# Dense stage of a two-layer graph network: tanh, product and state of a GRU unit moved ahead of the next unit's operations in the order of ScalarE and VectorE

**Profile.** How to read it: one execution, slowest core, us unless ns; L and a number is a source line. 1 busy time by engine, 2 the same in 40 slices (tenths; PEclk the granted TensorE clock), 3 DMA queues, 4 the chain that set the end, 5 groups by cost and what they waited for, 6 DMA issues and landing times. The chain is left out here.

```text
span 2696.3 us, 36503 instructions
## 1 busy us (share of the span) xinstructions
PE 2251.5 (84%) x7534; PEld 1230.1 (46%) x7534; DVE 1810.9 (67%) x3162; ACT 1360.2 (50%) x2429; POOL 1666.9 (62%) x1678
## 2 busy tenths in 40 slices
PE   6999999999999999999935555549996998688886
PEld 2444444444444444444423333326663665454544
DVE  4666565666666566566537777759995998566664
ACT  5766676776677677667612322215452444122222
POOL 3335665565666556565267777747765774666775
PEclk9999999999999999999966666669998999888888
DMA  3445554444434444444234434412221222111211
GB/s 118 128 120 114 110 130 121 119 129 118 123 116 132 119 121 127 119 124 118 89 88 115 117 109 114 114 44 54 56 54 37 61 56 51 41 43 47 50 48 43
DMA packets 263787, 251.74 MB, mean 93 GB/s; under 512 B 67112, under 2 KB 203329, under 8 KB 263738
## 3 DMA queue, kind: packets, MB, share of 16 engines
q1 hardware_dynamic: 203490, 206.22, 27.1%
q0 software_dynamic: 59200, 44.60, 7.6%
q10 hardware_dynamic: 1048, 0.40, 0.1%
HBM read 84.79 MB, written 166.80 MB: 93 GB/s over the span
## 5 line engine op out<-in xcount | busy, mean ns | idle before, releaser
L1439 PE MATMUL bank<-arena,Whh 128*128 128x500 f32 x1800 | 862.7, 600 | 46.4 <-DVE arena L981 29.8
L730 POOL TENSOR_TENSOR arena<-arena 128x500 f32<-128x500 f32 x300 | 373.4, 1245 | 484.1 <-ACT arena L1239 480.7
L1439 PEld LDWEIGHTS bank<-arena,Whh 128*128 128x128 f32 x1800 | 304.0, 191 | 430.6 <-DVE arena L981 243.2
L824 POOL DMA_INDIRECT work<-h_rows,row_stage x300 | 399.3, 1331 | 139.8 <-POOL row_stage L821 69.9
L966 DVE SCALAR_TENSOR_TENSOR bank<-bank,bias_h,arena 128x500 f32<-128x500 f32 x300 | 224.1, 747 | 334.4 <-PE bank L1439 294.3
L777 POOL DMA_INDIRECT arena<-h_rows,row_stage x200 | 255.5, 1278 | 94.4 <-issue 48.5
L1545 PE MATMUL bank<-work,Wet 128*128 128x500 f32 x600 | 274.4, 602 | 24.5 <-DVE work L1112 24.5
L1234 ACT ACTIVATE arena<-bank,bias_g 128x500 f32<-128x500 f32 x300 | 203.8, 679 | 144.1 <-PE bank L1439 144.1
L977 DVE SCALAR_TENSOR_TENSOR bank<-arena,bank 128x500 f32<-128x500 f32 x300 | 202.9, 676 | 40.4 <-ACT bank L1220 38.0
L1413 PEld LDWEIGHTS bank<-ident,arena 128*125 128x125 f32 x1200 | 174.4, 188 | 117.9 <-issue 116.6
L1239 ACT ACTIVATE arena<-bank,bias_g 128x500 f32<-128x500 f32 x300 | 204.4, 681 | 37.6 <-PE bank L1439 33.2
(11 more groups left out here) (183 smaller groups left out, 4106.3 us busy)
## 6 DMA issues: line engine op xcount, KB each, us to landing
h_rows<-arena SPq DMA_DIRECT2D x100, 448.0 KB
h_rows<-arena SPq DMA_DIRECT2D x200, 224.0 KB
arena<-in_x SPq DMA_DIRECT2D x100, 224.0 KB
out<-arena SPq DMA_DIRECT2D x100, 224.0 KB
h_rows<-work SPq DMA_DIRECT2D x75, 224.0 KB
work<-slot_type SPq DMA_DIRECT2D x25, 250.0 KB, 4.2
work<-slot_dst SPq DMA_DIRECT2D x24, 250.5 KB, 3.5
h_rows<-zero_rows SPq DMA_DIRECT2D x25, 224.0 KB
```

The costliest lines, as they stand in the source:

```text
L730: p.tensor_tensor(Keep[:, l % 2, :], Zg[:, l % 2, :], Fd[:, par * LANES + l, :] if s == 0 else Hd[:, l, :], ALU.mult).then_inc(d_keep, 1)
L824: p.indirect_dma_start(HG[:, b, j * D:(j + 1) * D], None, h_rows[t], bass.IndirectOffsetOnAxis(ap=row_stage[:, b, 0, j:j + 1], axis=0),).t ...
L1439: m.matmul(banks[3 * b + k][:, 0:T], Whh[:, k, :], state, start=True, stop=True).then_inc(d_mm, 1)
```

**Timings so far.**

| | before |
|---|---|
| median of 3 runs | 2696.99 us |
| the profiled execution, its own time | 2698.1 us |
| its span in the profile | 2696.3 us |
| dense stage | the first 1350 us or so, 52.6 us for a group |
| busy in 700 to 1000 us: TensorE, ScalarE, VectorE, GpSimd | 285, 213, 186, 186 of 300 us |
| TensorE's granted clock in 700 to 1000 us | 1.00 (full speed, 2.4 GHz) |
| DMA share in 700 to 1000 us | 0.43 |

**Reference program.**

```python
h = jnp.maximum(_layernorm(x), 0.0)
x = x + attention(h, edges)                  # 0 for a node that no edge ends in
h = features = jnp.maximum(_layernorm(x), 0.0)
for _ in range(3):                           # STEPS
    a = segment_sum(message(h, etypes, src), dst, N)   # 0 for a node that no edge ends in
    gi = a @ W_ih.T + b_ih
    gh = h @ W_hh.T + b_hh
    r = sigmoid(ir + hr); z = sigmoid(iz + hz)
    n = tanh(in_ + r * hn)
    h = (1.0 - z) * n + z * h
gate = sigmoid(concat([h, features]) @ i_w.T + i_b)
x = x + gate * (h @ j_w.T + j_b)
```

**Change tried.**

`finish_unit` (take and state, on VectorE) of unit q-1 stood behind `m` of unit q; now that of unit q itself stands at the end of unit q, behind the residual or the statistics that the unit may have. `tanh_of` of unit q-1 stood behind the two sigmoids of unit q on ScalarE; now that of unit q stands there. The calls behind the last unit go. The operations and their number stay the same.

```diff
@@ VectorE, group @@
                             residual(g - 1, 1 - par, LANES - 1)
                         if STATS_AT <= s * LANES + l < STATS_AT + LANES and not last:
                             dense_stats(g + 1, 1 - par, s * LANES + l - STATS_AT)
-                finish_unit(g, par, STEPS - 1, LANES - 1)
+                        finish_unit(g, par, s, l)
                 for l in range(LANES):
@@ VectorE, dense_unit @@
                 v.scalar_tensor_tensor(out=banks[3 * b + 2][:, 0:T], in0=banks[3 * b + 2][:, 0:T], scalar=bias_h[:, 2:3],
                                        in1=Rg[:, b, :], op0=ALU.add, op1=ALU.mult).then_inc(d_m, 1)
-                if q >= 1:
-                    finish_unit(g, par, (q - 1) // LANES, (q - 1) % LANES)
@@ ScalarE, dense_unit @@
                 a.activation(Zg[:, b, :], banks[3 * b + 1][:, 0:T], ACT.Sigmoid, bias=bias_g[:, 1:2]).then_inc(d_z, 1)
-                if q >= 1:
-                    tanh_of(g, (q - 1) // LANES, (q - 1) % LANES)
+                tanh_of(g, s, l)
@@ ScalarE, group @@
                         if s == STEPS - 1 and l >= 2 and not last:
                             feature_copy(g + 1, 1 - par, l - 2)
-                tanh_of(g, STEPS - 1, LANES - 1)
                 for l in range(LANES):
```

**Effect.** Change in run time: +3.2%.

The changed kernel takes 2785.05 us (median of 4 runs, 2783.70 to 2788.43) against 2698.11 us for the kernel before on the same chip: 1.032 times, with a 95% interval of 1.030 to 1.034. It is slower by 87 us, near the forecast 2782 us.

What follows compares the result with a forecast made beforehand. Per dense group, a loop over units bounds units 0 to 7 and busy ScalarE bounds units 8 to 11. A later transpose, +3.7 us in 23 or 24 groups, adds 85 us: 2782 us, range 2735 to 2840.

Steps and rivals of the forecast that it cites:

- The loop of units 0 to 7 opens: Dense stage, units 0 to 7: state no longer waits for the next unit's m; TensorE about 3.4 us sooner, at most 4.4.
- The keep of unit 7 ends about 28.7 us into the group: GpSimd's keep, behind the reciprocal deviation, holds state, m and tanh (2.2 us); first norm near 30.9 us instead of 28.9.
- Units 9 to 11 lose 0.4 to 0.6 us each: ScalarE waits for m (0.75 us) with only the second sigmoid as filler: about 1.7 us on the 13.7.
- The sum: TensorE's transpose starts at 46.4 us instead of 42.7, +3.7 us in each of 23 or 24 groups: +85 us, 2782 us.
- The other side: ScalarE regains its waits and TensorE keeps 3.4 us per group over 24 groups: 2615 us; faster was given 0.08.

**Why the prediction was right, and where its terms were off.**

The main cause of the 87 us: in units 8 to 11, where ScalarE also norms the next group and has no time to spare, the new order makes it stand still until m of the same unit is there, above all in unit 8, where m (VectorE's n bank plus bias, times r) stands behind the state of unit 7, which waits for GpSimd's keep. ScalarE waited 0.0 us ahead of the tanh before and 189.3 of 900 us after. With ScalarE's norm put ahead of the tanh, so that it fills this wait, the changed kernel took 2701.99 us instead of 2785.05, though VectorE still waited 3.10 us per group for the keep. The new order in units 7 to 11 alone took 2794.71 us, and in units 0 to 6 alone 2671.75 us, against 2698 to 2699 us for the kernel before.

Point by point:

- *The loop of units 0 to 7 opens; TensorE gains about 3.4 us there.* Right in kind, a little too large: unit 8 began 23.28 us into the group instead of 25.86, a gain of 2.6 us, and 22.86 us into the groups from 780 us on, a gain of 3.0. With units 7 to 11 left in the old order the kernel gained 27 us. In the changed kernel most of it is lost again, because ScalarE's first norm follows the keep of unit 7 and not TensorE; about 10 us are left, the difference between 2794.71 us without the new order in units 0 to 6 and 2785.05 with it.
- *The keep of unit 7 ends about 28.7 us into the group, and state, m, tanh and the first norm follow, at 30.9 instead of 28.9.* Right: the keep ended at 28.50 us and the norm began at 30.54 (28.88 before); from 780 us on it was 28.07 and 30.12. Proof that this chain matters only in the new order: with GpSimd's pow (2.94 us, the slow step of the reciprocal deviation) left out, the changed kernel took 2704.07 us and the kernel before 2696.52, a gain of 81 us in one and about 2 in the other. The Trainium skill says, in "TensorE: Matmul & The Clock Gate", section "Architectural detail: the array is 16× 32×32, not 1× 128×128", that ScalarE and VectorE take their instructions strictly in order; the trace agrees, as r of unit 8 was written at 748.3 us and TensorE had turned to unit 9 at 748.34, yet m ran at 751.73, right behind the state of unit 7.
- *Units 9 to 11 lose 0.4 to 0.6 us each, 1.7 in all.* The size was off. Without the clock a unit loses 0.37 us (4.07 from norm to norm instead of 3.70): the tanh began 0.92 us behind the start of the second sigmoid instead of 0.56. Of this 0.25 is idle time; the rest, 0.1, is an overlap that the wait undoes, as the sigmoid takes 0.67 us and the tanh had begun 0.56 us behind its start. That makes 1.1 us in all.
- *Not forecast: TensorE's clock.* In units 9 and 10 its granted clock fell from 1.00 to 0.50, behind two waits of TensorE, one for the state of unit 7 that the keep held and one for ScalarE's copy. The tanh of unit 10 waited 1.65 us in a group where the fall was long and 0.67 where it was short, against 0.25 in units 9 and 11; what it waited above 0.25 us adds up to about 15 of the 87 us over the 24 groups. The loss does not hang on it: with the new order in units 7 to 11 alone the clock stood at 1.00 from 970 to 1270 us, and a group still took 56.3 us instead of 52.48 (56.8 where the clock fell). The same page of the Trainium skill, section "What's actually happening", gives TensorE's clock two levels, 1.2 and 2.4 GHz, set by how busy the engine has been recently; the trace agrees on the levels, with 0.50 and 1.00.
- *The sum: +3.7 us in each of 23 or 24 groups, 2782 us.* The measured 2785.05 us lies this near in part by luck. In the ten groups from 780 us on a group lost 2.7 us where the fall of the clock was short and 4.0 where it was long, 2.9 on average instead of 3.7: the first norm began 1.2 us later than before instead of 2.0, units 9 to 11 cost 1.1 instead of 1.7, and the clock added the rest. By 24 such groups the loss would be about 70 us, as an estimate. The nine groups between 255 and 779 us lost 4.9 us each on average. In part that is a term the forecast did not have: VectorE waited 7.2 us for the next group's rows between 370 and 690 us, which it never did there before, and unit 8 began about as much later there, all groups taken together. For the two groups between 255 and 382 us, which lost 7 us each, the cause stays open in part. The gain of units 0 to 7 entered the sum only through the keep of unit 7, which ended 1.1 to 1.5 us earlier than before.
- *The other side, TensorE keeping the gain, 2615 us.* The nearest to it, the new order in units 0 to 6 alone, kept 2 us of a group in the later groups (50.5 us) and 27 us in all. In earlier groups VectorE waited for the next group's rows here too (8.0 us between 370 and 690 us).

**What to carry to other kernels.**

Putting the end of a unit ahead of the start of the next on an engine that works in order shortens the unit's latency, but makes the engine wait inside the unit. That pays where the latency sets the pace (here units 0 to 6, 1.1% of the time) and costs where the engine itself is the limit (units 7 to 11): choose the order stretch by stretch. Where the short order is wanted all the same, put independent work of that engine into the wait: VectorE's take waited 0.80 us for the tanh in units 6 and 7 and not at all in units 3 to 5, where the statistics stand ahead of it, and the norm ahead of the tanh on ScalarE won back 83 us. Before moving an operation forward, look at what its inputs wait for at the slowest place in the loop, here a keep behind 5 us of other GpSimd work, for which the old order had slack.

**What the runs showed of the hardware.**

Waits of VectorE and ScalarE reached TensorE's clock. In one group of the changed kernel TensorE's weight loads waited 2.06 us for a state and 3.09 us for a copy within 6 us, its granted clock fell to 0.50, and six passes took 4.99 us instead of 2.68. With the pow left out a wait of 1.88 us ahead of the same transpose left the clock at 1.00. The lengths of the waits alone don't tell whether it falls: with the norm ahead of the tanh the same two waits, 2.05 and 1.56 us, came with a fall to 0.50 in one group (at 923 us), and 2.04 and 1.56 us with none in the next (at 975 us).

A single GpSimd pow on 125 x 16 elements took 2.94 us where its other operations on that shape took 0.21 to 0.24.
